# A recommendation tower on one core: chunks 2 to 4 transpose their gathered tiles one at a time instead of two together

## The chip, the core and the metric

The kernel runs on one core of a Trainium2 chip. Its engines work side by side: TensorE (PE in the profile, its weight loads PEld), VectorE (DVE), ScalarE (ACT), GpSimd (POOL) and SyncE (SP), which only issues DMAs here. The metric is the device time of one execution in microseconds, the median of three runs.

## What is computed

For 2048 samples, 40 embedding tables give 40 fields of 64 numbers each. All 780 pairs of fields meet in a bilinear form with a 64x64 matrix of their own, and the 780 results go with 16 dense numbers through a small network.

```python
e = jnp.stack([tbl_0[ids[:, 0]], ..., tbl_39[ids[:, 39]]], axis=1)      # 2048 x 40 x 64
vi, vj = e[:, i_idx, :], e[:, j_idx, :]                                 # 780 pairs
z = jnp.einsum('bpe,bpe->bp', jnp.einsum('bpd,pde->bpe', vi, W), vj)    # 2048 x 780
h = jnp.concatenate([z, dense_ctx], axis=1)
h = jnp.maximum(h @ W_top1 + b_top1, 0.0)
h = jnp.maximum(h @ W_top2 + b_top2, 0.0)
y = h @ W_top3
```

## The kernel before

The samples go in four chunks of 512 (numbered 0 to 3 in the code, so chunks 2 to 4 of the title are 1 to 3 there). Two fields make a tile of 128 columns, so a chunk has 20 tiles. GpSimd gathers a tile's rows with indirect DMAs (eight for each tile of a chunk of four sample blocks). PE transposes them with 128x128 transposes, four for each tile, into `u`, and ScalarE copies them from there to `emb`, where the fields stand on the partitions.

A chunk has N = 196 **steps**, numbered through the whole program as c * N + n. A step is one write of `u` by PE and one product by VectorE. A column step (124 of them) multiplies fields by pair matrices, VectorE multiplies by another field (`prod`, L1066), and PE later sums two such products with a third kind of matmul into `zacc` (a "sum", L1196, one for every two column steps). A row step (72) puts samples on the partitions; VectorE multiplies by gathered rows (L1035), and the products must still be added up over 64 columns. For about 70% of the row steps ScalarE does that (a **reduction**: 16 activations with an accumulator, L926), for the others VectorE or GpSimd.

`u` has three buffers (`UBUF` = 3) that go round over everything that writes there: pair steps, transposes ("a visit" below), the turning of the row sums (`turn`, two for each chunk, early in the next chunk), and four groups of the top network (`top`). PE waits, before a write, until the write three before it has been read: a pair step by VectorE, a visit or a turn by ScalarE's copy.

All engines walk through one list, `ORDER`, made ahead of time. A visit stands at the step `LANDING` steps behind the step at which its tile's last gather is issued. For ScalarE's sake `make_room` then holds a reduction back, if a visit, a turn, a top group or a copy of `zacc` is less than two steps away, and lets it go behind that. ScalarE does its list strictly in that order.

In chunk 0 a visit takes one or two tiles of half the samples; in the other chunks it takes two tiles, eight transposes, and ScalarE copies 128x1024 numbers at once. Tiles 4 and 5 also need two copies into `emb_swap`. A row ring of three (`ROW_RING`) lets VectorE run up to three of ScalarE's reductions ahead.

Of the kernel before, what the change touches and what calls it, by code (L numbers as in the profile page):

```python
# [60 lines left out]
SINGLE = range(4, 10)  # L61
# [6 lines left out]
TOP_GROUPS = M1 // 2 + M2 // 2 + 1  # L68


TOP_FIRST = 20
TOP_EVERY = 19
# [96 lines left out]
def tiles_used(step):  # L169
    if step[0] == "two":  # L170
        return tiles_used(step[1]) + tiles_used(step[2])
    if step[0] == "row":
        return sorted({at // 2 for runs in runs_of(step[1]) for at, _, _ in runs})
    tiles = {*banks_of(step), *(moving(step, h, e) for h in (0, 1) for e in (0, 1))}
    return sorted({HUB if t == SWAP else t for t in tiles})
# [54 lines left out]
N = len(WHOLE)  # L230
# [21 lines left out]
def parts(c):  # L252
    return range(PARTS) if c == 0 else range(1)
# [8 lines left out]
def blocks_of(c, q):  # L262

    count = SUB // len(parts(c))
    return range(q * count, (q + 1) * count)


def part_of(c, n):
    return n * len(parts(c)) // N
# [171 lines left out]
def emb_before(c, i):  # L441

    x = c * TSTEPS + i - EMB_RING
    return EMB_LAST[divmod(x, TSTEPS)] if x >= 0 else None
# [7 lines left out]
def issue_step(c, q, f, s):  # L452

    if c == 0 and q == 0:
        return 0
    f += blocks_of(c, q).index(s) / len(blocks_of(c, q))
    i, j = int(f // 4), f % 4
    here = NEEDS[c, q, i]
    before = NEEDS[c, q, i - 1] if i else here - 4
    in_time = c * N + before + j * (here - before) / 4 - 14  # L460
    begin, every = CHUNK_STEPS[c] if c else (FIRST_PART, FIRST_STEPS)
    steady = begin + every * f
    return max(1, int(min(in_time, steady)))


def tiles_at(c, t, q):

    return range(t, t + (1 if (c, q) == (0, 0) and t in SINGLE else 2))


def make_transposes():

    out = []
    for c in range(CHUNKS):
        for q in parts(c):
            new, t = [], 0
            while t < T:
                new.append((c, t, q))
                t += len(tiles_at(c, t, q))

            out += sorted(new, key=lambda x: x != (0, MADE[0], 0))
    return out


TRANSPOSES = make_transposes()
TURN_OF = {(c, x, q): n for n, (c, t, q) in enumerate(TRANSPOSES) for x in tiles_at(c, t, q)}


# [5 lines left out]
def make_transpose_steps():  # L494

    out = []
    for c, t, q in TRANSPOSES:
        i = t // 2
        need = c * N + min(n for n, s in enumerate(STEPS[c]) if part_of(c, n) == q and {*tiles_at(c, t, q)} & {*tiles_used(s)})
        if c == 0 and q == 0:  # L500
            at = max(need - TRANSPOSE_LEAD, 0)
        else:
            issued = issue_step(c, q, 4 * i + 3, blocks_of(c, q)[-1])
            at = min(need - TRANSPOSE_LEAD, issued + LANDING[c])
            if emb_before(c, i) is not None:
                at = max(at, emb_before(c, i) + 2)
            assert issued <= at <= need
        out.append((at, c, t, q))
    return out


TRANSPOSE_STEPS = make_transpose_steps()


def make_top_steps():

    out = []
    for c in range(1, CHUNKS):
        at = [x for x, *_ in TRANSPOSE_STEPS if c * N + TOP_FIRST <= x < (c + 1) * N - TOP_EVERY][:TOP_GROUPS]
        while len(at) < TOP_GROUPS:  # L520
            at.append(at[-1] + TOP_EVERY)
        out += at
    return out


TOP_STEPS = make_top_steps()


# [838 lines left out]
```

## Time and profile before

| | |
|---|---|
| median of 3 runs | 1137.68 us (1136.94 to 1139.37) |
| the profiled execution | 1136.5 us, its span 1134.7 us |
| PE busy | 1110.8 us, 98% of the span |
| VectorE busy | 959.0 us, 85% |
| ScalarE busy | 861.2 us, 76% |
| GpSimd busy | 740.1 us, 65% |
| mean granted TensorE clock | 0.995 of full speed |

A share of busy time says little here, since PE's matmuls overlap and their ends are modelled; the distance from the start of one step's matmuls to the start of the next one's says how fast PE goes. A wait is the idle time of an engine ahead of an instruction, put down to what ended it.

### The profile page before, as it was taken

The page shows a single profiled execution, that of the slowest core. Times are in us where ns is not written, and L with a number is a line of the kernel's source. Part 1 is how long each engine was busy: PE and PEld are TensorE (multiplying, and loading weights), DVE is VectorE, ACT ScalarE, POOL GpSimd, SP SyncE. Part 2 cuts the span into 40 slices and gives each one's busy share as a digit, 9 for nine tenths or more (in the row PEclk, how much of TensorE's full clock was granted, in tenths as well). Part 3 has the DMA queues.
Part 4 walks back from the last instruction along what each step waited for, and adds up shares of the span by engine and source line. Part 5 has one row for each costly group of instructions (what it writes and reads, how often), then busy time and mean ns, then how long its engine had stood idle before and what let it go on. Part 6 is the DMA issues. An engine that isn't in the chain of part 4 may idle for free.

```text
span 1134.7 us, 52519 instructions
## 1 busy us (share of the span) xinstructions
PE 1110.8 (98%) x21300; PEld 514.0 (45%) x21300; DVE 959.0 (85%) x841; ACT 861.2 (76%) x6611; POOL 740.1 (65%) x891
## 2 busy tenths in 40 slices
PE   7799999999999999999999999999999999999999
PEld 4366676566643333333465333333355333333333
DVE  6899989999757699999987868999985888999970
ACT  2876768999948579999885656698983756699971
POOL 7767777777756448888886745788885656422310
PEclk9899999999999999999999999999999999999999
DMA  6454544544322333332232233323322233221000
GB/s 185 122 164 131 130 124 132 132 132 132 76 70 64 86 97 88 80 77 74 79 73 58 84 83 83 88 70 80 79 72 62 68 84 94 63 61 60 21 2 19
DMA packets 60957, 98.80 MB, mean 87 GB/s; under 512 B 17061, under 2 KB 17077, under 8 KB 60714
## 3 DMA queue, kind: packets, MB, share of 16 engines
q1 hardware_dynamic: 35876, 65.08, 19.1%
q0 software_dynamic: 20224, 20.75, 9.6%
q10 hardware_dynamic: 4614, 9.61, 2.7%
q8 instruction: 168, 2.75, 1.0%
q14 instruction: 75, 0.61, 0.2%
HBM read 95.37 MB, written 0.01 MB: 84 GB/s over the span
## 4 chain that ended last, share of the span: by engine, by line
PE 84%; ACT 7%; POOL 3%; issue 2%; DVE 2%; DMA 1%; DVEq 0%
PE u L1182 33%; PE u L1168 19%; PE zacc L1196 17%; PE u L1238 7%; ACT row_prod L926 7%; PE u L1111 3%; POOL gathered L812 3%; PE u L1255 2%; DVE prod L1066 1%; PE u L1226 1%; POOL first_fields L812 1%; DVE row_prod L1035 1%; DMA gathered<-tbl,index 0%; PE u L1214 0%; ACT emb L880 0%
## 5 line engine op out<-in xcount | busy, mean ns | idle before, releaser
L926 ACT ACTIVATE row_prod<-row_prod 128x64 f32<-128x64 f32 x3248 | 776.3, 242 | 52.0 <-DVE row_prod L1035 51.2
L1066 DVE TENSOR_TENSOR prod<-u,emb 128x1024 f32<-128x1024 f32 x496 | 588.7, 1218 | 76.6 <-PE u L1182 75.7
L812 POOL DMA_INDIRECT gathered<-tbl,index x512 | 486.2, 950 | 210.4 <-issue 107.1
L926 ACT ACTIVATION_READ_ACCUMULATOR row_prod<-row_prod 128x1 f32 x3248 | 613.8, 189 | 0.0
L1182 PE MATMUL u<-emb,weights 64*32 64x512 f32 (+1 forms) x9760 | 524.1, 507 | 2.7 <-DVE prod L1066 1.4
L1168 PE MATMUL u<-row_weights,emb 64*32 64x512 f32 (+5 forms) x5632 | 334.7, 518 | 7.0 <-ACT emb L880 2.2
L1182 PEld LDWEIGHTS u<-emb,weights 64*32 64x32 f32 x9760 | 205.1, 107 | 232.9 <-issue 114.4
L1035 DVE TENSOR_TENSOR row_prod<-u,first_fields 128x1024 f32<-128x1024 f32 x203 | 247.2, 1218 | 46.5 <-PE u L1168 45.6
L1196 PE MATMUL zacc<-prod,band 64*32 64x512 f32 (+1 forms) x4960 | 278.3, 505 | 0.5 <-DVE prod L1066 0.5
L834 POOL TENSOR_TENSOR row_prod_p<-row_prod_p 128x512 f32<-128x512 f32 (+4 forms) x210 | 129.5, 617 | 96.9 <-DVE row_prod_p L1035 91.0
L1168 PEld LDWEIGHTS u<-row_weights,emb 64*32 64x32 f32 x5632 | 115.1, 107 | 145.5 <-issue 52.3
L1196 PEld LDWEIGHTS zacc<-prod,band 64*32 64x32 f32 x4960 | 107.5, 107 | 113.7 <-issue 101.2
L812 POOL DMA_INDIRECT first_fields<-tbl,index x120 | 114.2, 951 | 40.6 <-issue 24.6
L880 ACT ACTIVATE emb<-u 128x1024 f32<-128x1024 f32 (+2 forms) x53 | 42.7, 811 | 77.6 <-PE u L1111 66.6
L1238 PE MATMUL u<-z,w12s 128*128 128x512 f32 x192 | 84.1, 595 | 0.0
L945 ACT ACTIVATE h<-u,b1s 128x512 f32<-128x512 f32 x16 | 10.6, 685 | 76.6 <-PE u L1226 41.1
L1035 DVE TENSOR_TENSOR row_prod_p<-u,first_fields 128x1024 f32<-128x1024 f32 x42 | 51.1, 1217 | 9.5 <-PE u L1168 9.5
L1238 PEld LDWEIGHTS u<-z,w12s 128*128 128x128 f32 x192 | 35.9, 190 | 45.1 <-issue 44.8
L1035 DVE TENSOR_TENSOR row_prod_v<-u,first_fields 128x1024 f32<-128x1024 f32 x43 | 52.3, 1217 | 1.8 <-PE u L1168 1.3
L1076 DVE TENSOR_REDUCE row_sums<-row_prod_v 128x16 f32<-128x1024 f32 x43 | 51.0, 1210 | 0.0
L1111 PE MATMUL u<-ident,gathered 128*128 128x128 f32 x256 | 37.6, 282 | 6.2 <-DMA gathered<-tbl,index 6.1
L1111 PEld LDWEIGHTS u<-ident,gathered 128*128 128x128 f32 x256 | 27.2, 141 | 34.1 <-issue 14.5
(41 smaller groups left out, 182.3 us busy)
## 6 DMA issues: line engine op xcount, KB each, us to landing
weights<-w_pairs SPq DMA_DIRECT2D x155, 256.0 KB
row_weights<-w_rows SPq DMA_DIRECT2D x90, 256.0 KB
gathered<-tbl,index POOLq DMA_INDIRECT x512
w12s<-w_top ACTq DMA_DIRECT2D x8, 832.0 KB
w12s<-w_top ACTq DMA_DIRECT2D x4, 512.0 KB
first_fields<-tbl,index POOLq DMA_INDIRECT x120
h<-tbl SPq DMA_DIRECT2D x2, 224.0 KB
h<-tbl ACTq DMA_DIRECT2D x2, 224.0 KB
```

The lines of the kernel that those rows point to most:

```text
L812: pool.indirect_dma_start(out=to, out_offset=None, in_=tables[2 * t + e], in_offset=bass.IndirectOffsetOnAxis(ap=index[:, col:col + 1].bit ...
L834: nc.gpsimd.tensor_tensor(to, x[:, :, 0:width], x[:, :, width:2 * width], ALU.add).then_inc(rows_reduced_p if last else halved, 1)
L880: nc.scalar.activation(emb[:, first:first + count, at], u[:, BUFFER[o], 0:count, at], ACT.Copy).then_inc(emb_ready, 1)
L926: last = nc.scalar.activation(x, x, ACT.Copy, accum_out=row_sums[:, c % 2, s, q:q + 1])
L1035: nc.vector.tensor_tensor(result, products, x, ALU.mult).then_inc(prod_ready, 1)
L1066: nc.vector.tensor_tensor(result, products, x, ALU.mult).then_inc(prod_ready, 1)
L1076: nc.vector.tensor_reduce(row_sums[:, c % 2, s, q:q + 2 * FF], x, mybir.AxisListType.X, ALU.add).then_inc(rows_reduced_v, 1)
L1111: last = nc.tensor.transpose(u[:, b, h, s * P:(s + 1) * P], x, ident[:, :])
L1168: last = nc.tensor.matmul(u[g * TILE:(g + 1) * TILE, b, h, places], emb[half, emb_at(c, at // 2), samples_of], row_weights[half, x % PIECE ...
L1182: last = nc.tensor.matmul(u[of, b, h, to], weights[half, x % WRING, unit, of], y, start=True, stop=True)
L1196: last = nc.tensor.matmul(zacc[TILE * cg:TILE * cg + TILE, bank, samples(c, q)], band[half, TILE - 1 - r:2 * TILE - 1 - r], prod[half, (c ...
L1238: last = nc.tensor.matmul(u[:, b, m, :], w12s[:, x % 2, m * FULL + q, :], z_blocks(c, q)[:, 0, :], start=(first == 0 and q == 0), stop=(fi ...
```

## The change

A visit of chunks 1 to 3 takes one tile instead of two. It is put `LANDING` steps behind the last gather of its own tile. The second tile of a former pair keeps the pair's step (two go 4 and 2 steps later); the first one goes ahead of it, mostly by 7 to 10 steps (the list has 30 visits more). The top groups keep to the second tiles (`t % 2`), so they stay where they were, except for the first group of the second and of the fourth chunk, 4 and 2 steps later.

```diff
 def tiles_at(c, t, q):
-    return range(t, t + (1 if (c, q) == (0, 0) and t in SINGLE else 2))
+    return range(t, t + (1 if c or q == 0 and t in SINGLE else 2))
...
-            issued = issue_step(c, q, 4 * i + 3, blocks_of(c, q)[-1])
+            issued = issue_step(c, q, 2 * tiles_at(c, t, q)[-1] + 1, blocks_of(c, q)[-1])
...
-        at = [x for x, *_ in TRANSPOSE_STEPS if c * N + TOP_FIRST <= x < (c + 1) * N - TOP_EVERY][:TOP_GROUPS]
+        at = [x for x, _, t, _ in TRANSPOSE_STEPS if t % 2 and c * N + TOP_FIRST <= x < (c + 1) * N - TOP_EVERY][:TOP_GROUPS]
```

First PE's instructions at steps 299 to 305, in the second half of chunk 1, before. L1182 are column steps, L1168 row steps, L1196 a sum.

```order
L1182 MATMUL u<-emb,weights 32x512 x8
L1168 MATMUL u<-row_weights,emb 32x512 x8
L1182 MATMUL u<-emb,weights 32x512 x8
L1196 MATMUL zacc<-prod,band 32x512 x8
L1182 MATMUL u<-emb,weights 32x512 x8
L1168 MATMUL u<-row_weights,emb 32x512 x8
L1182 MATMUL u<-emb,weights 32x512 x16
```

The same steps of PE with the change, where the first tile of chunk 2 has a visit of its own (L1111).

```order
L1182 MATMUL u<-emb,weights 32x512 x8
L1168 MATMUL u<-row_weights,emb 32x512 x8
L1182 MATMUL u<-emb,weights 32x512 x8
L1196 MATMUL zacc<-prod,band 32x512 x8
L1182 MATMUL u<-emb,weights 32x512 x8
L1111 MATMUL u<-ident,first_fields 128x128 x4
L1168 MATMUL u<-row_weights,emb 32x512 x8
L1182 MATMUL u<-emb,weights 32x512 x16
```

Four of the eight transposes that stood together ten steps later have moved here, between step 302 and step 303.

ScalarE at the same place, before: L893 is the copy of `zacc`, L926 x16 one reduction, L880 the copy of a visit.

```order
L926 ACTIVATE row_prod,row_sums<-row_prod 128x64 x64
L893 ACTIVATE z<-zacc 128x1024
L926 ACTIVATE row_prod,row_sums<-row_prod 128x64 x48
L880 ACTIVATE emb<-u 128x1024
L926 ACTIVATE row_prod,row_sums<-row_prod 128x64 x96
```

ScalarE there with the change.

```order
L926 ACTIVATE row_prod,row_sums<-row_prod 128x64 x64
L893 ACTIVATE z<-zacc 128x1024
L926 ACTIVATE row_prod,row_sums<-row_prod 128x64 x16
L880 ACTIVATE emb<-u 128x512
L926 ACTIVATE row_prod,row_sums<-row_prod 128x64 x32
L880 ACTIVATE emb<-u 128x512
```

The reduction that was held for the copy of `zacc` now stands between it and the copy of the new visit, and one copy of two tiles has become two.

ScalarE where chunk 1 begins, before. L905 and L909 are the copies of the two turns of chunk 0's row sums.

```order
L893 ACTIVATE z<-zacc 128x2x256
L926 ACTIVATE row_prod,row_sums<-row_prod 128x64 x48
L905 ACTIVATE z<-u 128x1024
L880 ACTIVATE emb<-u 128x1024
L926 ACTIVATE row_prod,row_sums<-row_prod 128x64 x48
L909 ACTIVATE z<-u 64x512 x2
```

ScalarE there with the change.

```order
L893 ACTIVATE z<-zacc 128x2x256
L926 ACTIVATE row_prod,row_sums<-row_prod 128x64 x16
L880 ACTIVATE emb<-u 128x512
L926 ACTIVATE row_prod,row_sums<-row_prod 128x64 x32
L905 ACTIVATE z<-u 128x1024
L880 ACTIVATE emb<-u 128x512
L926 ACTIVATE row_prod,row_sums<-row_prod 128x64 x48
L909 ACTIVATE z<-u 64x512 x2
```

The copy of tile 8 has moved ahead of two reductions and of the first turn; that of tile 9 still stands behind the turn, but PE's transposes for it now come three steps after the turn (at step 209) and not right behind it (at step 206).

## Rows read from the trace of the kernel before

**Rows 1.** The page: each engine's busy us, its share of the span, instructions.
```profile
PE 1110.8 (98%) x21300; PEld 514.0 (45%) x21300; DVE 959.0 (85%) x841; ACT 861.2 (76%) x6611; POOL 740.1 (65%) x891
```

**Rows 2.** PE's instructions in time, 451 to 470 us: start, length, line, operands, count.
```profile
453.81 1.06 PE L1168 MATMUL u<-row_weights,emb 64*32 64x512 f32 x16
...
463.25 1.06 PE L1196 MATMUL zacc<-prod,band 64*32 64x512 f32 x16
464.11 1.06 PE L1182 MATMUL u<-emb,weights 64*32 64x512 f32 x16
465.10 1.09 PE L1111 MATMUL u<-ident,first_fields 128*128 128x128 f32 x8
466.13 1.09 PE L1182 MATMUL u<-emb,weights 64*32 64x512 f32 x16
```

**Rows 3.** The same, 129 to 136 us: a visit of four transposes.
```profile
130.12 1.07 PE L1182 MATMUL u<-emb,weights 64*32 64x256 f32 x32
131.12 0.66 PE L1111 MATMUL u<-ident,gathered 128*128 128x128 f32 x4
131.70 2.04 PE L1182 MATMUL u<-emb,weights 64*32 64x256 f32 x64
```

**Rows 4.** PE's own waits, 300 to 1100 us: total, times, longest.
```profile
PE u L1168 <- ACT emb L880: 2.2, 2, 1.2
PE u L1168 <- ACT z L905: 2.1, 1, 2.1
PE zacc L1196 <- DVE prod L1066: 0.5, 1, 0.5
```

**Rows 5.** VectorE in time, 430 to 440 us, around a visit; idle time in brackets.
```profile
434.00 2.35 DVE L1066 TENSOR_TENSOR prod<-u,emb 128x1024 f32<-128x1024 f32 x2
436.95 1.23 DVE L1035 TENSOR_TENSOR row_prod<-u,first_fields 128x1024 f32<-128x1024 f32 x1 [0.61 <-PE u L1168]
```

**Rows 6.** ScalarE's groups by form: busy us, mean ns, idle before.
```profile
L880 ACT ACTIVATE emb<-u 128x1024 f32<-128x1024 f32 x30 | 30.6, 1019 | 44.9 <-PE u L1111 44.8
L880 ACT ACTIVATE emb<-u 128x512 f32<-128x512 f32 x17 | 9.9, 596 | 28.6 <-PE u L1111 17.6 <-PE u L1127 11.0
```

**Rows 7.** The chain that ended last: one of its pieces (start, length, what).
```profile
491.10 22.93 ACT row_prod L926 x192
```

**Rows 8.** Engines in stretches: PE, PEld, DVE, ACT, POOL busy (count), PEclk, DMA, GB/s.
```profile
206.50:304.80 98.30, 94.64 (x2704) 60.05 (x2704) 90.56 (x79) 95.50 (x747) 74.20 (x80) 1.00 0.46 121
454.30:560.00 105.70, 104.46 (x1888) 38.59 (x1880) 101.01 (x89) 100.90 (x807) 91.11 (x115) 1.00 0.30 79
725.40:835.00 109.60, 108.65 (x1996) 40.65 (x1988) 105.05 (x93) 104.58 (x839) 94.57 (x120) 1.00 0.31 79
```

**Rows 9.** The same for 25 us around the start of chunk 1.
```profile
300.00:325.00 25.00, 22.88 (x365) 12.45 (x350) 15.63 (x14) 19.28 (x135) 18.90 (x21) 0.93 0.29 62
```

**Rows 10.** PE in time, 510 to 519 us: a visit, and what waits behind it.
```profile
511.25 1.09 PE L1111 MATMUL u<-ident,gathered 128*128 128x128 f32 x8
512.27 1.97 PE L1182 MATMUL u<-emb,weights 64*32 64x512 f32 x32
514.02 1.07 PE L1196 MATMUL zacc<-prod,band 64*32 64x512 f32 x16
516.34 1.09 PE L1168 MATMUL u<-row_weights,emb 64*32 64x512 f32 x16 [1.24 <-ACT emb L880]
```

**Rows 11.** ScalarE in time, 452.9 to 454.9 us: a copy of zacc, then a reduction's first activation.
```profile
453.38 1.02 ACT L893 ACTIVATE z<-zacc 128x1024 f32<-128x1024 f32 x1 [1.20 <-PE zacc L1196]
454.30 0.25 ACT L926 ACTIVATE row_prod<-row_prod 128x64 f32<-128x64 f32 x1
```

**Rows 12.** PE in time, 296 to 322 us: the two turns (L1214) and a wait.
```profile
301.67 1.09 PE L1182 MATMUL u<-emb,weights 64*32 64x512 f32 x16
304.88 1.51 PE L1168 MATMUL u<-row_weights,emb 64*32 64x320 f32 x28 [2.12 <-ACT z L905]
...
315.49 0.63 PE L1214 MATMUL u<-ident,row_sums 128*64 128x128 f32 x4
```

## The prediction

> **What bounds the kernel now.** I read the page first. PE is busy for 98% of the span, VectorE for 85%, ScalarE for 76% [rows 1]. The first number is modelled, so I looked at the starts of PE's instructions instead. A sum that starts at 463.25 is followed by a column step at 464.11 [rows 2]: 0.86 us from start to start. That pitch repeats from entry to entry through chunks 1 to 3, without a gap, and PE's own waits between 300 and 1100 us come to under 5 us [rows 4]. None of them is for a gather. Three steps need on average three writes of `u` and about one sum, four entries of 0.86 for three products: 3.4 us. Two products in a row take VectorE 2.35 us and one alone 1.23 [rows 5], so they follow each other by 1.13, three in 3.4 us. The two run in step, but it is PE that never pauses, and what is added to PE's list is added to the time, unless a wait goes for it.
>
> ScalarE is the third party. Over the whole span it has slack, but not in the second half of a chunk, where no top group gives it a rest: 95.5 of 98.3 us before chunk 1, 100.9 of 105.7 before chunk 2, 104.6 of 109.6 before chunk 3 [rows 8]. One reduction takes 22.93 / 6 = 3.82 us there (192 records are six reductions of 32) [rows 7], and nothing breaks into it.
>
> **The added visits.** PE does the same 240 transposes in chunks 1 to 3, in 60 visits instead of 30. A visit of eight starts 0.99 us after the step ahead of it and is followed by the next one 1.03 us later (464.11, 465.10, 466.13) [rows 2]; less the 0.86 that the step ahead takes anyway, it costs 1.16 us. A visit of four stands in chunk 0: 130.12, 131.12, 131.70 [rows 3], so 1.00 + 0.58 - 0.86 = 0.72 us. These are tiles of half the samples, but the same instruction and the same count. Two visits of four cost 1.44, so each pair pays 0.28 us more, and 30 pairs pay **8.4 us**. In front of a top group the second half of a pair stands as the pair did; I take the same price. From below: if only the bare lead-in counted (0.14), 4.2 us.
>
> **The copies.** ScalarE copies 128x1024 in 1019 ns and 128x512 in 596 ns [rows 6]; two small ones take 173 ns longer than a large one, 5.2 us over 30 pairs. None of it is on the path where ScalarE idles, and about half the pairs lie in the stretches of rows 8, where it does not. The Trainium skill has two rules in one place (Perfetto Trace Analysis, section Optimizing Scalar/DVE Operations): group small operations where the engine is saturated, and break them up where it is not but makes others wait. By the first the change would cost the 5.2 us once more, by the second it should let PE go on earlier; the stretches above say that the first applies to half the pairs. The sum below goes by the waits themselves.
>
> **When PE waits for a copy.** After a visit PE can write `u` twice; the third write needs the copy done. The visit of 511.25 shows it: two column steps, a sum, and then a row step that waits 1.24 us for ScalarE's copy [rows 10]. So PE can go on for 0.58 + 2 x 0.86 = 2.3 us after the start of a small visit, 3.2 if a sum lies between. A copy that comes behind a reduction of 3.82 us, begun just then, is later than that.
>
> The new list makes this at two places.
> - Visit of tile 0 of chunk 2, at step 303. ScalarE copies `zacc` at 453.38 and begins a reduction at 454.30 [rows 11], now with the visit's copy behind it: 454.30 + 3.82 + 0.6 = 458.7. PE is at step 303 at 453.81 [rows 2]; the visit begins at 453.95 and PE needs the buffer at 453.95 + 2.3 = 456.25. It waits **2.4 us**. Both sides hang on PE's sums, so earlier delays move them together.
> - The second turn of chunk 0. Now PE's turn starts at 315.49 [rows 12], and ScalarE, which comes from the first turn, a copy and three reductions, ends its copy just in time. Let T be the end of the copy of the first turn (304.88 now [rows 12]). With the change PE writes step 208 at T, tile 9 at T + 1.0, and ScalarE copies that at T + 1.6 to T + 2.2, with three reductions held behind it (11.5) and then the turn's two copies (1.2): T + 14.9. PE meanwhile goes through eight entries (about 7.2), the turn (0.56), a step with its lead-in (1.0) and the new visit (0.58), and stands at the third write at T + 11.0. It waits **3.9 us**; I take 3.8.
>
> One place gets better. At 301.67 PE writes a step and then waits 2.12 us for the turn's copy, and its granted clock falls to a mean of 0.93 for that window [rows 9, 12]; about 3.1 us in all. With the change tile 9 no longer stands there. But T moves: by the copy of tile 8, now ahead of it, and four more copies (0.8), and by as much as 4 if two held reductions idle until their visits come, since ScalarE has no slack in these 98 us [rows 8]. With +2, step 209 begins at 308.4, against 308.1 now; of that 1.4 is the price of five added visits, counted already, so the net is **-1.1 us**.
>
> The other visits in the three stretches: today 15 of them, with ScalarE busy 95 to 97% [rows 8]. If the copy met ScalarE anywhere in a reduction, the large copy leaves PE 1.8 us on average, and the mean wait would be (3.82 - 1.8)^2 / 7.64 = 0.53, 8 us in 15 visits; the trace has 2.2 [rows 4], a quarter, because reductions are held back. The small copy leaves 2.2, so 0.34 for each of 27 visits, a quarter of it 2.5. Against the 2.2 of today that is **+0.3 us**.
>
> Waits together: 2.4 + 3.8 - 1.1 + 0.3 = 5.4. VectorE does the same products and the same reductions, some of them at other steps; gathers are issued as before and each tile's visit keeps its distance to its own last gather. Both cost nothing, as long as PE's waits show no gather.
>
> **Sum.** 1136.5 (the profiled execution) + 8.4 + 5.4 = 1150.3. The median of the runs is 1137.68, 1.2 above that execution, so **1151.5 us**.
>
> **The rivals.**
> - *Only the visits count* (20%). The two long waits fail to appear, since ScalarE catches up whenever PE is late, and the waits of rows 4 that go (4.3) make room for the new ones. 1137.7 + 8.4 = 1146.1. For it: all the engines are coupled, and a wait at one place shortens the next.
> - *ScalarE becomes the bound* (16%). Held reductions leave it idle until the visit comes; today it waits 44.8 us ahead of 30 large copies [rows 6], 1.5 each. If 14 added visits of the three stretches cost this in full, ScalarE's time grows by 21 us plus 14 times 0.09, and since it has only 12.6 us of slack in those stretches [rows 8], 9.7 come on top of the forecast's sum: 1161.
> - *VectorE is what counts, and the change helps it* (7%, the other side). The pair's visit leaves VectorE idle for 0.61 us [rows 5] out of the 1.16 that PE spends, the rest being covered by products in store. A small visit of 0.72 would leave 0.17, two of them 0.34, so 0.27 would be saved on each pair, 8.1 us: 1129.6. It decides if PE had pauses between its steps that the store could fill again between visits; rows 2 show none, but the margin between 0.86 x 4 and three products is thin. The Trainium skill (Perfetto Trace Analysis, section Identifying the Most-Contended Engine) holds matmul busy time for a bad measure of TensorE and takes the busy share of weight loads instead; by that, 45% here, PE would have room and this rival would be the forecast. The distances from start to start in rows 2 speak against it.
> - *It cancels* (7%). The waits of rows 4 go (4.3), the slow clock with them (1), nothing new comes for it, and in the last part of chunk 0, where VectorE also has reductions, 1 to 2 us of the added visits are hidden: 1137.7 + 8.4 - 6.8 = 1139.3, inside 0.2%.
>
> **How the numbers follow.** The forecast has 50%, with 1147 to 1157 as its own range (each of the two long waits missing, or with a slow clock of 1.3 us behind it, as at 304.88). The range from 1143 to 1161 takes in "only the visits" with its uncertainty and the lower half of "ScalarE becomes the bound". A change of this kernel within 0.2% (2.3 us) can hardly be told from none. Faster by more: 0.07, same: 0.07, slower: 0.86.
>
> **What would show it.** Right: 1.00 and 0.58 around visits of four in chunks 1 to 3; a wait of PE of 2 to 3 us for L880 near step 303, and one of 3 to 4 us for L909 some 15 us after the start of chunk 1's first turn; the wait for L905 at the first turn shorter; VectorE idle more in total. Wrong: if PE's waits for ScalarE stay under 5 us in total, the visits alone count; if visits of four cost 0.6 or less in the middle of a chunk, or PE shows waits for VectorE behind them, the base of 8.4 is too large; if PE waits for a gather ahead of a first tile, the landing distance was too short for it; if ScalarE is busy with no idle time through whole chunks, it has become the bound.

## The result and the profile after

The changed kernel takes **1164.3 us** (1162.3 to 1167.1), 26.4 us more than the kernel before beside it (1137.9). The ratio is 1.0229, its 95% interval 1.0212 to 1.0245. The direction was forecast; the size was not: 13.8 us were forecast, and the time lies above the range.

The page after: busy us, share and instructions of each engine, as [rows 1].

```profile
PE 1127.3 (97%) x21300; PEld 509.5 (44%) x21300; DVE 964.2 (83%) x841; ACT 864.2 (74%) x6641; POOL 740.1 (64%) x891
```

PE has the same instructions and 16.5 us more busy time, ScalarE has 3.0 us more for its 30 further copies. The span of this execution is 28.0 us longer than that of before (1162.7 after 1134.7), so the other 11.5 us are idle time of PE. PE's waits between 300 and 1100 us, where the kernel before had three kinds [rows 4] (total, times, longest):

```profile
PE u L1168 <- ACT z L909: 4.6, 2, 4.1
PE u L1182 <- ACT emb L880: 3.1, 5, 2.0
PE u L1168 <- DVE prod L1066: 0.8, 3, 0.4
PE u L1182 <- ACT z L905: 0.7, 1, 0.7
PE u L1168 <- DVE row_prod L1035: 0.4, 2, 0.3
PE u L1182 <- DVE prod L1066: 0.4, 1, 0.4
PE u L1182 <- DVE row_prod L1035: 0.4, 2, 0.2
PE u L1168 <- DVE row_prod_p L1035: 0.3, 1, 0.3
PE u L1238 <- DVE prod L1066: 0.2, 1, 0.2
```

The two long waits that were forecast are there (4.1 and 2.0), the wait for L905 went from 2.1 to 0.7, and there is something that was not forecast: ten short waits for VectorE (DVE), 2.5 us in all, where there had been one of 0.5.

**The visit at step 303.** PE, as [rows 2]; the last row shows what it waits for:

```profile
467.44 1.07 PE L1182 MATMUL u<-emb,weights 64*32 64x512 f32 x16
468.44 0.66 PE L1111 MATMUL u<-ident,first_fields 128*128 128x128 f32 x4
469.02 1.09 PE L1168 MATMUL u<-row_weights,emb 64*32 64x512 f32 x16
470.03 1.09 PE L1182 MATMUL u<-emb,weights 64*32 64x512 f32 x16
473.13 1.09 PE L1182 MATMUL u<-emb,weights 64*32 64x512 f32 x16 [2.01 <-ACT emb L880]
```

ScalarE at the same time, as [rows 11]:

```profile
467.77 1.02 ACT L893 ACTIVATE z<-zacc 128x1024 f32<-128x1024 f32 x1 [0.56 <-PE zacc L1196]
468.69 0.25 ACT L926 ACTIVATE row_prod<-row_prod 128x64 f32<-128x64 f32 x1
...
472.51 0.57 ACT L880 ACTIVATE emb<-u 128x512 f32<-128x512 f32 x1
```

The visit has the forecast distances, 1.00 and 0.58. ScalarE begins a reduction at 468.69, after the copy of `zacc`, and comes to the visit's copy 3.82 us later. The third write behind the visit is late by 3.10 - 0.86 = 2.24 us.

**The second turn of chunk 0.** PE, as [rows 12]:

```profile
319.66 0.63 PE L1214 MATMUL u<-ident,row_sums 128*64 128x128 f32 x4
320.21 1.09 PE L1182 MATMUL u<-emb,weights 64*32 64x512 f32 x16
321.23 0.66 PE L1111 MATMUL u<-ident,gathered 128*128 128x128 f32 x4
325.98 1.96 PE L1168 MATMUL u<-row_weights,emb 64*32 64x320 f32 x28 [4.09 <-ACT z L909]
```

What follows the wait is seen in three windows (PE, PEld, DVE, ACT, POOL busy, then the granted clock), as [rows 9]:

```profile
326.00:331.00 5.00, 5.00 (x68) 2.94 (x76) 1.23 (x1) 5.00 (x39) 1.39 (x2) 0.50 0.26 62
331.00:336.00 5.00, 5.00 (x91) 3.36 (x79) 3.57 (x4) 3.26 (x28) 2.30 (x3) 0.88 0.07 18
336.00:341.00 5.00, 5.00 (x26) 2.24 (x14) 4.47 (x4) 0.60 (x1) 3.37 (x4) 1.00 0.16 30
```

After 4.09 us of idling PE is fully busy, but at a clock of 0.50 (the lower level, 1.2 GHz) for five us and at 0.88 for five more. The next four distances from start to start are 1.25, 0.25, 0.85 and 0.40 us longer than usual: 2.75 us more.

**A short wait.** One of many, behind the visit of tile 7 of chunk 2; PE in time:

```profile
552.63 1.07 PE L1168 MATMUL u<-row_weights,emb 64*32 64x512 f32 x16
553.49 1.07 PE L1182 MATMUL u<-emb,weights 64*32 64x512 f32 x16
554.49 0.66 PE L1111 MATMUL u<-ident,gathered 128*128 128x128 f32 x4
555.41 1.09 PE L1168 MATMUL u<-row_weights,emb 64*32 64x512 f32 x16 [0.27 <-DVE row_prod_p L1035]
```

VectorE in time, at the same place:

```profile
551.88 2.35 DVE L1066 TENSOR_TENSOR prod<-u,emb 128x1024 f32<-128x1024 f32 x2
554.14 1.22 DVE L1035 TENSOR_TENSOR row_prod_p<-u,first_fields 128x1024 f32<-128x1024 f32 x1
555.27 1.22 DVE L1066 TENSOR_TENSOR prod<-u,emb 128x1024 f32<-128x1024 f32 x1
556.70 1.23 DVE L1035 TENSOR_TENSOR row_prod<-u,first_fields 128x1024 f32<-128x1024 f32 x1 [0.21 <-PE u L1168]
```

The buffers go round: the step of 552.63 writes the first, the step of 553.49 the second, the visit the third, and the step of 555.41 wants the first again. VectorE reads that one until 555.36. PE waits 0.27 us for VectorE, and 1.3 us later VectorE waits 0.21 us for PE. In the kernel before the visit of eight lasts 1.02 us, and the steps behind it go on without a wait for VectorE [rows 10].

**By stage.** Differences (us) between the starts of the same steps, after less before, from the two traces. The second row is what the added visits cost at their own price (0.72 us for a visit of four, from 1.00 and 0.58 as forecast, and 1.15 for one of eight); the third is the rest.

| steps | 138-200 | 200-240 | 240-300 | 300-311 | 311-400 | 400-490 | 490-600 | 600-690 | sum |
|---|---|---|---|---|---|---|---|---|---|
| after less before | 2.5 | 6.4 | 2.3 | 3.1 | 1.1 | 3.1 | 2.8 | 3.4 | 24.8 |
| added visits | 0.4 | 0.9 | 0.9 | 0.7 | 0.7 | 1.5 | 1.5 | 1.5 | 8.0 |
| rest | 2.0 | 5.6 | 1.5 | 2.4 | 0.3 | 1.7 | 1.3 | 1.9 | 16.8 |

From step 690 on the difference is 0.0; another 0.7 of added visits lies at steps 100 to 138. The table leaves out the first 138 steps, since these vary between executions: 192.1 us in the trace of before, 197.1 in that of e3 below, whose list is the same there. Steps 200 to 240 vary as well: where this trace has 6.4, those of e2 and e5, with the same list there, have 6.0 and 5.1.

The same starts, taken step by step, show where the rest lies. Behind step 240, and without steps 303 to 305, it is 6.8 us. Of these, 3.8 are lost at twelve steps where a visit of four is followed by a wait for VectorE. At waits for ScalarE's copies the balance is 0.1: four new ones come, and the two of the kernel before (1.24 and 0.95 us) go. The other 2.8 are lost in small amounts at steps with no wait long enough to be listed.

### The profile page after: what moved, and what is told of

It reads as the page before. It is cut to its first block, busy times and chain, and to the rows that moved or that the text cites. A ratio compares the mean times of both kernels' runs of the same rounds, so it can differ in the third digit from the quotient of the medians.

```text
span 1162.7 us, 52625 instructions
## 1 busy us (share of the span) xinstructions
PE 1127.3 (97%) x21300; PEld 509.5 (44%) x21300; DVE 964.2 (83%) x841; ACT 864.2 (74%) x6641; POOL 740.1 (64%) x891
## 3 DMA queue, kind: packets, MB, share of 16 engines
q8 instruction: 168, 2.75, 1.0%
## 4 chain that ended last, share of the span: by engine, by line
PE 73%; DVE 9%; ACT 8%; issue 7%; POOL 2%; DMA 0%; DVEq 0%; ACTq 0%
PE u L1182 29%; PE u L1168 17%; PE zacc L1196 15%; ACT row_prod L926 7%; PE u L1238 7%; DVE prod L1066 5%; PE u L1111 2%; DVE row_prod L1035 2%; PE u L1255 2%; POOL gathered L812 1%; PE u L1226 1%; DVE row_prod_v L1035 1%; POOL first_fields L812 1%; ACT emb L880 1%; DVE row_sums L1076 1%
## 5 line engine op out<-in xcount | busy, mean ns | idle before, releaser
L926 ACT ACTIVATE row_prod<-row_prod 128x64 f32<-128x64 f32 x3248 | 776.7, 244 | 46.1 <-DVE row_prod L1035 45.3
L926 ACT ACTIVATION_READ_ACCUMULATOR row_prod<-row_prod 128x1 f32 x3248 | 619.7, 191 | 0.0
L1182 PE MATMUL u<-emb,weights 64*32 64x512 f32 (+1 forms) x9760 | 526.0, 507 | 9.8 <-ACT emb L880 3.1
L1168 PE MATMUL u<-row_weights,emb 64*32 64x512 f32 (+5 forms) x5632 | 337.0, 519 | 11.1 <-ACT z L909 4.6
L1182 PEld LDWEIGHTS u<-emb,weights 64*32 64x32 f32 x9760 | 201.3, 107 | 237.1 <-issue 119.3
L1196 PE MATMUL zacc<-prod,band 64*32 64x512 f32 (+1 forms) x4960 | 280.1, 506 | 0.5 <-DVE prod L1066 0.5
L1168 PEld LDWEIGHTS u<-row_weights,emb 64*32 64x32 f32 x5632 | 114.1, 107 | 149.5 <-issue 63.4
L1196 PEld LDWEIGHTS zacc<-prod,band 64*32 64x32 f32 x4960 | 108.4, 107 | 112.5 <-issue 100.5
L880 ACT ACTIVATE emb<-u 128x512 f32<-128x512 f32 (+1 forms) x83 | 47.7, 576 | 104.9 <-PE u L1111 93.8
L945 ACT ACTIVATE h<-u,b1s 128x512 f32<-128x512 f32 x16 | 10.6, 686 | 80.5 <-PE u L1226 42.9
L1111 PEld LDWEIGHTS u<-ident,gathered 128*128 128x128 f32 x256 | 26.8, 141 | 52.9 <-issue 19.0
L1111 PE MATMUL u<-ident,gathered 128*128 128x128 f32 x256 | 42.9, 288 | 6.0 <-DMA gathered<-tbl,index 5.6
```

The source lines that it names most:

```text
L880: nc.scalar.activation(emb[:, first:first + count, at], u[:, BUFFER[o], 0:count, at], ACT.Copy).then_inc(emb_ready, 1)
L926: last = nc.scalar.activation(x, x, ACT.Copy, accum_out=row_sums[:, c % 2, s, q:q + 1])
L1111: last = nc.tensor.transpose(u[:, b, h, s * P:(s + 1) * P], x, ident[:, :])
L1168: last = nc.tensor.matmul(u[g * TILE:(g + 1) * TILE, b, h, places], emb[half, emb_at(c, at // 2), samples_of], row_weights[half, x % PIECE ...
L1182: last = nc.tensor.matmul(u[of, b, h, to], weights[half, x % WRING, unit, of], y, start=True, stop=True)
L1196: last = nc.tensor.matmul(zacc[TILE * cg:TILE * cg + TILE, bank, samples(c, q)], band[half, TILE - 1 - r:2 * TILE - 1 - r], prod[half, (c ...
```

## The experiments

Times are given as the difference to the kernel before that ran on the same chip beside them, with the ratio and its 95% interval; line numbers of an experiment's trace are shifted by its edit. The theory at first was that the cost hangs on the *places*, above all those where ScalarE is late; the rival was that it hangs on the number of *entries* in the lists. A third came out of e1.

**e1: two visits of four, but next to each other at the pair's old step.**

```diff
...
-            issued = issue_step(c, q, 2 * tiles_at(c, t, q)[-1] + 1, blocks_of(c, q)[-1])
+            issued = issue_step(c, q, 4 * i + 3, blocks_of(c, q)[-1])
...
-        if ... order[i + 1][0] != "top":
+        if ... order[i + 1][0] not in ("top", "transpose"):
```

> Each pair of tiles is still taken in two visits, but both stand at the pair's old step, one right behind the other. Places theory (the 26 us are 8.7 us for the added interruptions of PE's pair steps, plus waits at the places where a first tile's visit now stands): nothing is interrupted more often than before, and two adjacent visits cost 0.47 + 0.59 + 0.14 against 1.16, so 1138 to 1143 us. Rival, entries theory (every visit more costs about 0.9 us wherever it stands, because it takes one of the three buffers of u and a copy of its own): 30 entries, 1158 to 1166 us.

Measured: 1155.5 us, +15.6, ratio 1.0137 (1.0119 to 1.0155). Between the two. The same eight transposes at the same place cost 15.6 us more, so the places alone are not it. PE in time, at one pair:

```profile
475.56 1.07 PE L1182 MATMUL u<-emb,weights 64*32 64x512 f32 x16
476.56 1.23 PE L1111 MATMUL u<-ident,first_fields 128*128 128x128 f32 x8
478.26 1.09 PE L1182 MATMUL u<-emb,weights 64*32 64x512 f32 x16 [0.47 <-DVE prod L1066]
```

The eight transposes take 1.23 us, where the one visit took 1.09. But as two visits they hold two of the three buffers, the next write needs the buffer of the step just ahead of them, and VectorE is not done with that: 0.47 us, and about the same at most of the other pairs. Between 300 and 1100 us PE waits 29 times for VectorE, 11.0 us in all. Third theory (*buffers*): each visit takes one of three buffers and so a step of PE's lead over VectorE, and a visit of four is too short for VectorE to catch up.

**e2 and e3: the change in chunk 1 alone, and in chunks 2 and 3 alone.**

```diff
-    return range(t, t + (1 if c or q == 0 and t in SINGLE else 2))
+    return range(t, t + (1 if c == 1 or (c, q) == (0, 0) and t in SINGLE else 2))
...
```

(e3 has `c >= 2`; the part left out picks the visits at which the top groups stand.)

> Single visits in the second chunk alone (chunk 1 in the code), pairs in the last two. Places theory: it holds the wait at the second turn with the slow clock behind it (about 7 us) beside 10 times 0.29 and some small waits, so plus 10 to 13, 1148 to 1151 us. Entries theory: a third of the 26.4 us, plus 8.8, 1147 us or less.

> Pairs in the second chunk, single visits in the last two. Places theory: 20 times 0.29, the wait of 2.3 us behind the visit at step 303, and about 5 us of small waits, so plus 13 to 16, 1151 to 1154 us. Entries theory: two thirds, plus 17.6, 1155 to 1156 us. Both this and the run with the second chunk alone should add up to the whole change.

Measured: e2 1151.9 us, +12.0, ratio 1.0109 (1.0088 to 1.0130); e3 1155.1, +15.2, ratio 1.0138 (1.0118 to 1.0159). Both differences lie in the ranges of the places theory, 10 to 13 and 13 to 16. Together they are 27.2, the whole effect within its interval: the parts add up, and what happens in one chunk is not given back in another. The ten pairs of chunk 1 cost 12.0, the 20 of the others 15.2, since the two turns of chunk 0 lie among the ten.

**e4: the reductions of steps 204 and 207 on VectorE**, which takes 7.6 us off ScalarE's list ahead of the second turn.

```diff
+    on_vector |= {204, 207}
```

> The changed kernel, but two of the three reductions that ScalarE has between the two turns at the start of chunk 1 (steps 204 and 207) are done by VectorE. Places theory: ScalarE comes to the second turn 7.6 us earlier, so PE's wait of 4.1 us there and the slow clock behind it (about 2.8 us) go, and VectorE, idle for a third of this stretch, pays at most 2.3 us: 1157 to 1160 us. Entries theory, and the theory that held reductions cost time everywhere: within 1.5 us of the changed kernel, 1163 to 1166 us.

Measured: 1158.3 us, +18.4, ratio 1.0162 (1.0139 to 1.0186). Steps 200 to 240 now take as long as before (the stage's 6.4 fall to 0.0), with the wait of 4.09 and the slow clock gone. That part is ScalarE's lateness at the turns, with what the clock adds to it.

**e5: the visit of chunk 2's tile 0 at step 305.**

```diff
+        if (c, t) == (2, 0):
+            at += 2
         out.append((at, c, t, q))
```

> The changed kernel with the visit of chunk 2's tile 0 two steps later, at step 305 instead of 303, so that ScalarE's reduction behind the copy of zacc is over when the visit's copy comes. If the 2.25 us for which PE waits at 470.03 us in the changed kernel are a price of that place alone, this runs 2 to 3 us faster than the changed kernel (1161 to 1162.5). If the time is taken anyway by ScalarE, which is late in this stretch, it comes back at one of the next visits and the time stays at 1163.5 or more.

Measured: 1159.7 us, +20.5, ratio 1.0180 (1.0161 to 1.0199), 5.9 less than the change. More than expected. The traces differ by 4.6: 2.0 in steps 300 to 311, 0.4 behind them, and 2.2 in the first 240 steps, which the edit does not touch (1.3 of that behind the second turn's wait, where the clock fell less). So the edit is worth 2.4 us. The wait is a price of its place and does not come back. PE in time, at the new place:

```profile
468.06 0.66 PE L1113 MATMUL u<-ident,first_fields 128*128 128x128 f32 x4
469.06 1.09 PE L1184 MATMUL u<-emb,weights 64*32 64x512 f32 x16 [0.34 <-DVE row_prod L1037]
```

What is left there is a short wait for VectorE, right behind the visit.

**e6: no reduction held back.**

```diff
-HOLD = 2
+HOLD = 0
```

> The changed kernel with HOLD = 0: no reduction is held back for a visit's copy. If held reductions are what costs (ScalarE idles in front of each of the 30 added visits, and the whole runs after it), it is faster than the changed kernel by 2 us or more. If holding them is what keeps the waits for copies short, copies fall behind reductions of 3.8 us again and it is slower by 4 us or more.

Measured: 1164.1 us, +24.9, ratio 1.0216 (1.0198 to 1.0234), as the change itself. Neither expectation came. It is a draw of two effects. Steps 200 to 240 win 5.1 us (the turn's wait falls from 4.1 to 1.6) and steps 300 to 311 win 2.2, so ScalarE is late at these two places because reductions are held back there. The other stages lose 8.4 together, most of it in waits for visits' copies, of which there are nine now (PE's waits of e6, 200 to 1100 us):

```profile
PE u L1168 <- ACT emb L880: 6.6, 6, 1.8
PE u L1182 <- ACT emb L880: 4.5, 3, 2.0
```

**e7: the kernel before with split copies.** PE's list is untouched.

```diff
+                    for h in (0, 1):
+                        ins = nc.scalar.activation(emb[:, first + h, at], u[:, BUFFER[o], h, at], ACT.Copy)
+                    ins.then_inc(emb_ready, 1)
```

> The kernel before, PE's list untouched, but each visit of chunks 1 to 3 is copied to emb by two activations of 512 instead of one of 1024 (173 ns more for a pair). If the small waits behind the added visits come from ScalarE's longer work, it is slower than the kernel before by 3 to 8 us. If they come from the buffers of u (a visit of four takes one of the three and lasts less than a step, so PE comes back before VectorE has read the write two steps earlier), the copies cost next to nothing: 0 to 1.5 us.

Measured: 1139.2 us, +0.0, ratio 1.0001 (0.9987 to 1.0016). In the list of the kernel before, ScalarE's 30 further copies cost nothing that can be measured. The Trainium skill (Perfetto Trace Analysis, section Optimizing Scalar/DVE Operations) says that larger operations can help where the engine is saturated. Here ScalarE is busy for 95% and more of the stretches in which about half of these copies lie [rows 8], and their split did not show in the time.

**e8: two more transposes in each visit of four**, into the half of the buffer that nobody reads.

```diff
                         last = nc.tensor.transpose(u[:, b, h, s * P:(s + 1) * P], x, ident[:, :])
+                        if c and s < 2:
+                            nc.tensor.transpose(u[:, b, 1, s * P:(s + 1) * P], x, ident[:, :])
```

> The changed kernel with two more transposes in each of the 60 visits of four in chunks 1 to 3 (the first two blocks once more, into the half of the buffer that nobody reads). By the price of eight transposes against four (1.16 and 0.72 us) two cost 0.22 us, 60 times that is 13.2 us. If PE waits behind the short visits because VectorE has not yet read the buffer, the padding fills time in which PE would have waited, and the whole gets slower by only 5 to 9 us (1169 to 1173). If PE does not wait for VectorE there, the padding costs 12 to 14 us (1176 to 1178).

Measured: 1168.9 us, +29.7, ratio 1.0280 (1.0240 to 1.0320): only 3 to 6 us over the change, where the 120 transposes cost 13.2 by their price. More than half of that lies in time which PE loses anyway, as the buffers theory has it. From the start of a visit to the next step it is 0.80 us now, so the price is paid in full there; what goes are the waits. PE's waits for VectorE between 300 and 1100 us were ten, 2.5 us in all, and only this one is left:

```profile
PE u L1184 <- DVE prod L1066: 0.2, 1, 0.2
```

**e9: e4 and e5 together.**

> The changed kernel with both edits at once: the reductions of steps 204 and 207 on VectorE and the visit of chunk 2's tile 0 at step 305. If the two waits for ScalarE are separate prices, the savings of the two single runs (about 6 and 5 us) add up to 9 to 12 us: 1152.5 to 1155.5 us, and what is left over the kernel before is the price of the added visits and the small waits for VectorE behind them (14 to 17 us). If the waits hang together, or come back elsewhere, the saving is 7 us or less.

Measured: 1153.8 us, +14.6, ratio 1.0138 (1.0118 to 1.0159). The two prices add up. By the medians 12 us of the 26 are ScalarE's lateness at two places; by the stages of the traces it is 9.2, of which 6.5 lie in steps 200 to 240 and 2.4 in steps 300 to 400.

**e10 and e11: half products for VectorE** in chunks 1 to 3, in the kernel before and in the changed one. VectorE multiplies only half the samples of each column step. The other half of these products is left out, so the results are wrong and only the times are of use.

```diff
+                if c:
+                    products, result, x = products[:, :, 0:CB // 2], result[:, :, 0:CB // 2], x[:, :, 0:CB // 2]
                 nc.vector.tensor_tensor(result, products, x, ALU.mult).then_inc(prod_ready, 1)
```

> The kernel before, with VectorE multiplying only 256 of the 512 samples of each column step in chunks 1 to 3 (the other half of the products keeps old numbers); PE's list and ScalarE's are unchanged. It is the base for the next kernel. If PE alone sets the pace of the kernel before, the time stays within 4 us of it; if VectorE sets part of it, it falls by more.

> The changed kernel with the same half products in chunks 1 to 3, to be compared with the kernel before with half products. If the small waits behind the visits of four are waits for VectorE, they go, and the difference between the two is the price of the added visits (8.7 us) and what is lost to ScalarE at the first turns and at step 303 (3 to 7 us): 11 to 16 us. If they are not VectorE's, the difference stays near that of the whole kernels, 22 to 27 us.

Measured: e10 1137.3 us, -2.0, ratio 0.9991 (0.9978 to 1.0004); e11 1156.8, +17.6, ratio 1.0160 (1.0138 to 1.0181). VectorE's busy time falls by 168 us, and the kernel before gains nothing that can be told from none: there PE sets the pace. The changed kernel gains 8.8, so with half products the change costs 19.6, 6.8 less than in full. That is a smaller fall than expected, and not all of it is VectorE's. By the stages of the traces it is 5.7: 3.5 behind step 240, 1.6 in steps 200 to 240, where the clock fell less in the execution of e11 (a mean of 0.66 in the five us behind the wait), and 0.7 ahead of step 200, where the edit changes nothing. PE does not wait for VectorE any more between 300 and 1100 us. But its waits for ScalarE there grow from 8.4 to 10.6 us, since PE comes to the copies earlier (the wait behind step 271 goes from 0.34 to 0.84). Behind step 240 (without steps 303 to 305) the 3.8 us at waits for VectorE are gone and the 2.8 without a listed wait are 1.2, while the balance at copies is 2.1 instead of 0.1.

**e13 and e14: half products from step 138 on**, in the kernel before and in e9. Again the other half of the products is left out.

> The kernel before with VectorE multiplying only half the samples of each column step from step 138 on (late chunk 0 included), the other half of the products keeps old numbers. The base for the next kernel: within 3 us of the kernel before, since halving from chunk 1 on changed nothing (0.9991).

> The changed kernel with both edits that remove waits for ScalarE (reductions of steps 204 and 207 on VectorE, the visit of chunk 2's tile 0 at step 305) and with half products from step 138 on, against the kernel before with the same half products. If the price of the added visits, VectorE's reading of u and the two waits are all of it, the difference comes down to 8 to 12 us (of 26). If something else is lost, 14 us or more stay.

Measured: e13 1134.5 us, -4.6, ratio 0.9954 (0.9939 to 0.9969); e14 1145.2, +6.1, ratio 1.0053 (1.0034 to 1.0071). The change with both long waits removed and VectorE out of the way costs **10.7 us**, 8.7 of them the price of the added visits. PE's waits in e14 between 200 and 1100 us are nearly all for copies of visits and turns:

```profile
PE u L1188 <- ACT emb L883: 3.2, 6, 0.8
PE u L1174 <- ACT emb L883: 1.3, 2, 0.9
PE u L1174 <- ACT z L912: 1.2, 2, 0.7
PE u L1188 <- ACT z L908: 0.8, 1, 0.8
PE u L1188 <- DVE prod L1072: 0.3, 1, 0.3
```

VectorE is hardly the cause in late chunk 0 (steps 138 to 200): there the rest of 2.0 us only falls to 1.6. In the changed kernel 1.7 of it is lost at two waits for the copies of the visits at steps 138 and 154. e13 is below expectation, because VectorE holds PE up in that stretch in both kernels alike: it takes 78.0 us where the kernel before took 80.4 (and 79.9 in e14 where the changed kernel took 82.8).

**e12 and e15: a faster kernel before?** Two or three reductions on VectorE, to end the wait of 2.12 us of [rows 12].

```diff
+    on_vector |= {199, 202}
```

(e15 has 204 as well.)

> The kernel before, with the reductions of steps 199 and 202 on VectorE instead of ScalarE, so that ScalarE comes earlier to the copy of the first turn of chunk 0, for which PE waits 2.12 us at 304.88 us and loses about 1 us of clock behind it. If the wait is a price of that place alone, 2 to 3.5 us faster than the kernel before. If VectorE, which is nearly full, passes its two added reductions of about 1.2 us on to PE, no change or up to 1 us slower.

> The kernel before with three reductions (steps 199, 202 and 204) on VectorE. Two of them moved a wait of 2.12 us from the first turn to step 216, where PE waited 2.87 us for ScalarE. If ScalarE is late by less than one reduction of 3.8 us there, the third one ends both waits: 2.5 to 4 us faster than the kernel before (1135 to 1137). If VectorE passes the added work on to PE, no difference that can be measured.

Measured: e12 1138.6 us, -0.6, ratio 0.9994 (0.9982 to 1.0006); e15 1137.8, -1.3, ratio 0.9988 (0.9976 to 0.9999). In e12 the wait for the turn's copy is gone, and PE runs into the next thing. PE in time:

```profile
318.65 0.66 PE L1112 MATMUL u<-ident,gathered 128*128 128x128 f32 x4
321.64 1.11 PE L1112 MATMUL u<-ident,gathered 128*128 128x128 f32 x4 [2.33 <-DMA gathered<-tbl,index]
```

That tile's gather is late by as much as the copy had been. The expectation of e15 took this wait for ScalarE's, which was a misreading. In e15 the wait for the gather is 0.78 us and steps 200 to 240 are 2.3 us shorter, of which the median shows 1.3. No kernel that does the whole work is faster than the kernel before by more than 0.2%.

## Why the prediction was wrong

| term | forecast | measured (stage table) |
|---|---|---|
| added visits | 8.4 | 8.7 |
| visit at step 303 | 2.4 | 2.4 |
| the two turns of chunk 0 | 3.8 - 1.1 = 2.7 | 5.6 |
| all other visits | 0.3 | 8.8 |

- **The visits** cost what visits of four had cost in chunk 0: 1.00 and 0.58 us from start to start, where no wait follows them. The 8.7 is 30 times what two of them cost over one of eight (2 x 0.72 - 1.15).
- **Step 303** came as worked out, wait and size, and so did the place and cause of the wait at the second turn: 4.1 us for 3.8.
- **The turns** were mis-sized by the clock. The first turn lost 1.8 us (0.55, 0.15 and 1.09 at three entries) instead of 3.8 (2.36, 0.85, 0.60), a gain of 2.0 where 1.1 was forecast. But the sum took the second wait without what follows it, though [rows 9] showed a clock of 0.93 behind the shorter one; 2.75 us came on top, and some 0.7 in lead-ins and short waits around the new visits. The 2.75 holds for this execution: in that of e5 the same wait of 4.09 us cost 1.45 behind it.
- **All other visits: the step that failed** is "VectorE does the same products and the same reductions [...] Both cost nothing". The +0.3 beside it was for copies alone, and for copies it came near (0.1 behind step 240). The working counted what PE issues and when ScalarE copies, and left VectorE out. Rows 8, from which it took ScalarE's 95%, has VectorE at 101.0 of 105.7 us one column ahead: 96%. The pitch of 3.4 us for three steps was even seen to be VectorE's as well as PE's. And waits for VectorE behind the visits stood among the signs of being wrong, but as a sign that 8.4 was too large; they came, and on top of it.
- **What the runs showed in its place.** PE's lead over VectorE is what keeps PE going. A visit takes one of the three buffers and thereby a step of that lead, whatever its length; one of eight gives VectorE 1.15 us to catch up, one of four 0.72. e1 shows the wait, e8 that a longer visit ends it, and e10 and e11 that it goes when VectorE has less to do. For the size there are two readings of the 6.8 us behind step 240. With half products 3.5 of them go. Step by step 3.8 lie at waits for VectorE, and 1.6 more go with its work: 5.4. They differ because PE, once VectorE does not hold it up, waits more for ScalarE's copies (by 2.0).
- **What stays open.** 1.2 us behind step 240, without a listed wait, have no cause. Longer copies of ScalarE cost nothing in the kernel before (e7); whether they do in the changed list was not tried, and neither was a fourth buffer, the most direct test.
- **The rivals.** "ScalarE becomes the bound" gave 1161 and was nearest in time, but not in mechanism: ScalarE is busy for 74%, and in e6, where nothing is held back, the time is the same: holding costs 7.3 us at two places and saves 8.4 elsewhere. "Only the visits" is out, as is "it cancels". "VectorE is what counts" named the right engine with the wrong sign: it took a visit for time in which VectorE catches up, when a short visit takes buffer and gives little time. The rule beside it, of the Trainium skill (Perfetto Trace Analysis, section Identifying the Most-Contended Engine), to judge TensorE by its weight loads, 45% before and 44% after, would have left PE room for the added visits; from start to start they cost 0.72 us each, so here the distances were the better guide.

## What to carry to other kernels

Where two engines pass buffers round a ring and both are busy for over 95% of a stretch (here PE and VectorE), cost an insertion twice: by the time it takes, and by the buffer it holds. A short insertion takes lead without giving it back, and then the same work in two pieces is dearer than in one, though every piece alone is cheap. How short is too short depends on the margin between the two engines: here four transposes (0.72 us) were, six (0.94) hardly, against 1.13 us of VectorE's work for one buffer. And a wait of some us on TensorE is not costed by its length alone; look at what the granted clock does behind the longest wait that the trace has.

## What the runs showed of the hardware

The clock behind a wait of PE is not a matter of the wait's length alone. After 2.12 us of idling (304.80 to 310.00 of the kernel before) the mean granted clock was 0.67, after 1.98 us in e6 it was 0.66 for five us, but after 2.01 us at step 303 of the changed kernel, and after 2.21 us there in e3, it stayed at 1.00. After 4.09 us it was 0.50 for five us and 0.88 for five more in the changed kernel, and 0.66 and then 1.00 in e5, behind the same wait in the same list. What decides between these is not shown. Columns as in [rows 8]. The kernel before:

```profile
304.80:310.00 5.20, 5.12 (x84) 3.03 (x92) 2.10 (x2) 5.20 (x39) 3.98 (x5) 0.67 0.18 33
```

The kernel after, during and behind the wait at step 303:

```profile
470.00:475.00 5.00, 2.99 (x64) 0.97 (x64) 3.03 (x3) 5.00 (x40) 4.30 (x6) 1.00 0.35 83
475.00:480.00 5.00, 5.00 (x104) 1.77 (x93) 4.51 (x5) 5.00 (x43) 3.19 (x4) 1.00 0.11 20
```

Behind the waits of e3 (2.21 us), of e6 (1.98 us) and of e5 (4.09 us, two rows):

```profile
463.97:468.97 5.00, 5.00 (x96) 1.92 (x104) 3.31 (x3) 5.00 (x43) 3.20 (x4) 1.00 0.14 30
754.40:759.40 5.00, 5.00 (x64) 1.72 (x72) 2.87 (x3) 3.74 (x32) 3.24 (x5) 0.66 0.14 27
325.20:330.20 5.00, 4.99 (x81) 3.18 (x89) 1.23 (x1) 5.00 (x39) 2.81 (x4) 0.66 0.33 82
330.20:335.20 5.00, 5.00 (x88) 2.84 (x73) 4.86 (x5) 3.23 (x29) 2.82 (x4) 1.00 0.09 16
```

The second surprise is how evenly the stages repeat: from step 240 on, two executions of kernels whose lists agree in a stage differ there by 0.2 us or less (690 to the end: 0.0), so that a stage's difference of 0.5 us can be read, where medians of whole runs leave 2 us open.
